# One-element maxima in place of two copies, one GpSimd step moved forward, two sums on ScalarE moved back

**Trace summary.** The page is one execution under the profiler, slowest core; times in us unless marked ns, Lnnn a source line. Parts: engine busy times, 40 slices in busy tenths (PEclk is TensorE's granted clock), DMA queues, the critical chain, the costliest instruction groups (busy, mean ns, idle before and its releaser), DMA issues.

```text
span 742.9 us, 13472 instructions
## 1 busy us (share of the span) xinstructions
PE 724.1 (97%) x4154; PEld 415.0 (56%) x4182; DVE 575.6 (77%) x1235; ACT 488.7 (66%) x680; POOL 301.7 (41%) x341
## 2 busy tenths in 40 slices
PE   8898999999999999999999999999999999999997
PEld 7565576767666676766655444444444444444443
DVE  7799578787777778767777688888888888888874
ACT  3687455556555555654554777888778877887773
POOL 4766455555455655533655132233322332233300
PEclk9999899999999999999999999999999999999999
DMA  9975453444435343446377446655556555655552
GB/s 315 307 265 199 142 187 100 158 136 134 139 130 171 111 160 104 137 117 267 100 258 244 107 121 135 150 145 139 126 142 148 141 131 123 155 147 140 129 100 79
DMA packets 126654, 115.84 MB, mean 156 GB/s; under 512 B 87955, under 2 KB 88979, under 8 KB 126607
## 3 DMA queue, kind: packets, MB, share of 16 engines
q1 hardware_dynamic: 126319, 115.24, 53.1%
q10 hardware_dynamic: 288, 0.00, 0.0%
HBM read 71.70 MB, written 23.07 MB: 128 GB/s over the span
## 4 chain that ended last, share of the span: by engine, by line
PE 82%; DVE 7%; ACT 4%; issue 4%; POOL 3%; DMA 1%; POOLq 0%; DVEq 0%; ACTq 0%
PE bank L886 12%; PE bank L781 12%; PE bank L872 12%; PE bank L870 12%; PE bank L710 11%; PE bank L761 4%; PE bank L725 3%; PE bank L687 3%; PE bank L765 3%; PE bank L690 3%; PE bank L677 2%; PE bank L748 2%; ACT gate L1077 1%; ACT hid L1084 1%; DVE part L1188 1%
## 5 line engine op out<-in xcount | busy, mean ns | idle before, releaser
L872 PE MATMUL bank<-w_tern,xq_b 128*128 128x512 bf16 x512 | 194.0, 379 | 1.5 <-issue 0.7
L870 PE MATMUL bank<-w_tern,xq_b 128*128 128x512 bf16 x497 | 188.3, 379 | 2.3 <-DVE hid L1362 2.3
L987 ACT ACTIVATE probs<-bank 128x512 f32<-128x512 f32 x128 | 66.2, 605 | 105.9 <-PE bank L748 105.9
L886 PE MATMUL bank<-w_tern,hid_t 128*128 128x512 bf16 x499 | 128.1, 379 | 0.7
L1077 ACT ACTIVATE gate<-bank,s_gu 128x512 f32<-128x512 f32 x128 | 86.7, 679 | 53.4 <-PE bank L872 53.2
L1362 DVE TENSOR_TENSOR hid<-bank,gate 128x512 f32<-128x512 f32 x128 | 88.1, 688 | 38.6 <-ACT gate L1077 36.0
L575 POOL TENSOR_TENSOR ve<-mv,consts 128x1 f32<-128x1 f32 x32 | 6.1, 191 | 212.7 <-DVE mv L1237 212.7
L1365 DVE TENSOR_REDUCE hmax<-hid 128x1 f32<-128x512 f32 x128 | 87.8, 686 | 4.4
L870 PEld LDWEIGHTS bank<-w_tern,xq_b 128*128 128x128 bf16 x512 | 50.0, 98 | 70.1 <-issue 12.8
L1084 ACT ACTIVATE hid<-hid,consts,hq 128x1024 f32<-128x1024 f32 x62 | 76.7, 1237 | 14.7 <-DVE hq L1379 14.7
L1188 DVE TRANSPOSE_TENSOR_REDUCE part<-bank 128x16 f32<-128x512 f32 x128 | 80.3, 685 | 6.3 <-PE bank L729 6.3
(11 more groups left out here) (113 smaller groups left out, 1291.1 us busy)
## 6 DMA issues: line engine op xcount, KB each, us to landing
w_abs<-in_w_all SPq DMA_DIRECT2D x24, 512.0 KB, 4.6
w_raw<-in_w_all SPq DMA_DIRECT2D x24, 512.0 KB, 5.1
x_in<-in_x SPq DMA_DIRECT2D x32, 256.0 KB, 3.6
x_res<-in_x SPq DMA_DIRECT2D x32, 256.0 KB, 3.5
x_d<-x SPq DMA_DIRECT2D x32, 256.0 KB, 2.3
xl<-x_d SPq DMA_DIRECT2D x32, 256.0 KB, 2.8
x_b<-x_d SPq DMA_DIRECT2D x32, 256.0 KB, 3.2
out_y<-y_out SPq DMA_DIRECT2D x32, 256.0 KB, 2.0
```

The costliest lines, as they stand in the source:

```text
L870: nc.tensor.matmul(gates[:], xq_b[:, four, c, :], w_tern[:, unit_place(u), c, :], start=(c == 0), stop=(c == KC - 1))
L872: mm_ = nc.tensor.matmul(ups[:], xq_b[:, four, c, :], w_tern[:, unit_place(FU + u), c, :], start=(c == 0), stop=(c == KC - 1))
L886: mm_ = nc.tensor.matmul(YB[two][:], hid_t[:, four, quarter * KC + c, :], w_tern[:, unit_place(2 * FU + quarter), c, :], start=(quarter == ...
```

**Starting point.**

- median of 3 runs: 742.86 us (742.29 to 744.01)
- profiled execution: 744.71 us, span 742.9 us
- TensorE busy: 724.1 us (97%)
- VectorE, ScalarE, GpSimd busy: 575.6, 488.7, 301.7 us
- TensorE busy from 90 to 400 us: 309.00 of 310.00 us
- granted clock, 60 to 70, 70 to 80, 80 to 90, 90 to 400 us: 1.00, 0.74, 0.92, 1.00
- copy of `part` (L1192), 32 times: shortest 194, median 196, longest 1248 ns
- cast to `m_hi` (L1199), 32 times: shortest 180, median 182, longest 492 ns

**Task.**

```python
def reference(x, ctx, mask, Wq, bq, Wk, bk, Wv, bv, Wo, bo, w_gate, w_up, w_down):
    # x 8 x 512 x 512, ctx 8 x 120 x 512, 16 heads of 32
    h = layernorm(x)
    q, k, v = heads(h @ Wq + bq) / sqrt(32), heads(ctx @ Wk + bk), heads(ctx @ Wv + bv)
    a = softmax(where(mask == 0, -1e20, q @ k.T))
    x = x + (a @ v) @ Wo + bo
    h = layernorm(x)
    # bitlinear: activations quantised to 8 bits by their row maximum,
    # weights to -1, 0, 1 by the mean of their absolute values; inner width 2048
    return x + bitlinear(silu(bitlinear(h, w_gate)) * bitlinear(h, w_up), w_down)
```

**Modification.** The copy of `part` and the rounding copy to `m_hi` are each written as a reduction by maximum over an axis of one element, which gives the same values. GpSimd computes `low_att(3)` in slot 4 ahead of the normalised rows of slot 11 and ahead of `residual(0)`, where it stood behind both. ScalarE computes the sums 4 and 5 in slot 1 behind the exponentials and the first `high_wo`, where they stood ahead of the exponentials (sum 4 also ahead of `projected_q` and `turned_x`).

```diff
@@ gpsimd, slot(s)
                 if 2 <= s < 5:
                     low_wo(s - 1)
+                if s == 4:
+                    low_att(3)
                 if s < 5:
                     rstd1_of(s + 7)
                     norm1_apply(s + 7)
...
-                if 0 < s < 31:
+                if 0 < s < 31 and s != 4:
                     low_att(s - 1)
@@ scalar, slot(s)
                 if 1 <= s < CHUNKS // 3:
                     sum_abs(3 * s)
+                if 2 <= s < CHUNKS // 3:
                     sum_abs(3 * s + 1)
                 if 1 <= s < 5:
                     projected_q(s + 1, OX)
                     turned_x(s + 5, PJ)
-                if 1 <= s < CHUNKS // 3:
+                if 2 <= s < CHUNKS // 3:
                     sum_abs(3 * s + 2)
...
                 if s == 1:
                     high_wo(0)
+                if s == 1:
+                    sum_abs(4)
+                    sum_abs(5)
                 if 1 <= s < 4:
                     high_wo(s)
@@ vector, maxima(s) and split_max(s)
-                nc.vector.tensor_copy(part[:, :, 1, :], part[:, :, 0, :]).then_inc(part_out, 1)
+                nc.vector.tensor_reduce(part[:, :, 1, :], part[:, :, 0, :].unsqueeze(3), AX_X, ALU.max).then_inc(part_out, 1)
...
-                nc.vector.tensor_copy(m_hi[:], m_all[:]).then_inc(m_hi_out, 1)
+                nc.vector.tensor_reduce(m_hi[:], m_all[:].unsqueeze(2), AX_X, ALU.max).then_inc(m_hi_out, 1)
```

**Outcome.** New time over old: 0.9907, so faster.

The changed kernel took 736.37 us (median of 4 executions, 736.11 to 737.18), beside 743.1 us before: a ratio of 0.9907, 95% interval 0.9892 to 0.9922. Measured a second time on another occasion, beside 15 executions of the kernel before (median 743.89 us), it took 736.18 us: ratio 0.9895, interval 0.988 to 0.9911. The change saves some 7 us.

What follows compares the result with a forecast made beforehand. The prediction took TensorE to bound the kernel nearly everywhere. Its terms, 5.9 + 0.9 + 0.1 = 6.9 us, were to reach the end almost whole, giving 736.1 us, range 734.8 to 738.4 us.

Steps and rivals of the forecast that it cites:

- The term of 5.9 us for slot 5: Slot 5: with the low part computed first, TensorE's 2.59 us gap and the slow clock go, about 5.9 us.
- The term of 0.9 us for the copies: Slots 1 to 5: reductions are not held up by GpSimd as copies are; TensorE's waits go, about 0.9 us.
- The term of 0.1 us for the sums: Slots 1 and 2: TensorE's 1.0 us wait goes, but ScalarE's slot 2 work is pushed back; only 0.1 us.
- The counter-case: Slot 5: GpSimd delivers spread maxima late, gap and low clock return one product later, 743.0 us; chance within 0.2% 0.035.

**Why the prediction was right, and which of its terms were off.**

The prediction was 736.1 us, a gain of 6.9 us; the kernel took 736.37 us, 6.7 us less than before, and 7.7 us less in the second measurement. In what follows the time of a slot runs from the subtraction of the maxima (`take_max`) in the slot before to that in the slot itself.

**The main cause: TensorE no longer stands idle in slot 5.** It waited 2.59 us there for GpSimd's low part of slot 3, and in the profiled execution the granted clock was 0.74 between 70 and 80 us, with the four products behind the gap at 2.07 us instead of 1.20. With the low part computed first the wait is gone, the clock stays at 1.00, and slot 5 takes 10.23 us instead of 16.02 us. Taking this move alone out of the whole change raised the time from 736.18 to 741.82 us, 5.6 us; putting it alone into the kernel before won 4.1 us by the medians (739.59 against 743.68 us).

**The term of 5.9 us for slot 5 was right for the profile, and too large for about half of the executions.** The step took slot 6, with no gap, as what slot 5 would be, and the profiled slot gained 5.79 us. Its 5.88 us for slot 6 came from the chain and its 11.84 us for slot 5 from the timeline; by the timeline alone slot 6 takes 94.26 - 88.21 = 6.05 us, and the term would have been 5.79 us. It also foresaw the low part about 3 us earlier; seen from the first product of the projection it came 4.1 us earlier (4.66 us behind its start before, 0.56 us after). But the step took the low clock as a sure consequence of the gap. It is not: with the two sums alone moved, the same gap of 2.61 us was followed by products of 1.20 us and slot 5 took 13.11 us. So the gap costs about 2.9 us each time and, when the clock falls behind it, up to 2.9 us more. That the idle time is what lets the clock fall rests on two things. With 2.62 us of throw-away products in the gap the real products ran in 1.20 us behind it and slot 5 took 13.14 us. And over all runs 32 of 69 executions of kernels with the open gap had a mean clock (the granted clock averaged over the execution) of 0.995 or below, against 1 of 22 without it. What decides in a given execution whether it falls stays open. The Trainium skill, page "TensorE: Matmul & The Clock Gate", section "HAM oscillation", has TensorE wait for DMAs, longer than it waits here, and start the next work at half rate each time; the trace agrees in part: behind the gap eight equal products took 1.71 us from start to start of the next, against 0.89 us at the full clock, near the ratio of the levels 1.2 and 2.4 GHz, but this happened in some executions only. The same page of the Trainium skill (Part 1) says of the start of a kernel that the number of matmuls run at the low clock varies from run to run; the executions here vary in a like way, for of 39 of the kernel before 2 had a mean clock of 1.00 (741.46 us) and 21 one of 0.995 (743.66 to 744.82 us).

**The term of 0.9 us for the copies was right in its mechanism and half the size.** The step was that a reduction is not held up by GpSimd as the copy is. With the two reductions alone, slots 2 to 4 took 29.32 us and not 31.32, 2.0 us less. In slot 3 GpSimd's two-operand operation ran from 52.63 to 53.90 us and VectorE's copy, begun at 52.70, ended at 53.95 us; the reduction takes 0.22 us in the same place. Here is the changed kernel in slot 4, VectorE's reduction inside GpSimd's operation:

```profile
61.86 1.28 POOL L559 TENSOR_TENSOR att_lo<-rden,att_hi 128x512 fp32r<-128x512 f32 x1
...
61.92 0.22 DVE L1198 TENSOR_REDUCE part<-part 128x64 f32<-128x64 f32 x1
```

The Trainium skill, page "SBUF — State Buffer", section "Who interferes with whom", says that VectorE in a 2-port mode and GpSimd lock a shared port pair for a whole instruction, and its page "VectorE: DVE Perf Modes", section "The perf-mode tier table", gives such modes to `tensor_copy` but not to `tensor_reduce`. The trace agrees for this pair of operations, but not for every operation of GpSimd: inside one with a single tensor input the copy took 0.20 us (last section). What went wrong was the size. I read the gain from the printed waits, 1.1 us in all, and took one of the three to be in slot 5, where it would go with the gap. That reading was wrong: the waits were 0.16, 0.49 and 0.50 us in slots 2, 3 and 4, and the long copy of slot 5, at 72.83 us, fell into the gap and cost nothing. The waits also run from the modelled end of the matmul before, and understate the loss: in slot 3 the start of the transposition moved by 0.64 us against 0.49 us printed. The prediction also left out the rounding copy, which took 492 ns once, in slot 2, where it always takes 186 to 188 ns as a reduction; and slot 2 gained 0.55 us with the reductions, of which the waits for the copy hold only 0.16.

**The term of 0.1 us for the sums was right in the sum, for a reason partly other than given.** The step was that the wait of 1.0 us goes and that ScalarE, later with its work, takes nearly all of it back. Alone, the moved sums won 1.17 us in slots 2 to 4 and gave nothing back. Beside the reductions they won only 0.18 us: 29.14 us against 29.32 us. In the whole change slot 2 takes 9.35 us and slot 3 10.43 us (with the reductions alone 10.64 and 9.33), for in slot 3 ScalarE, which now does the sums later, sets the pace; the chain of the changed kernel shows it:

```profile
42.22 2.08 ACT w_abs L946 x4
44.30 0.57 ACT q_hi L968
44.87 0.49 ACT xn_hi L954
...
45.38 0.69 DVE xn_lo L1166
```

So the two gains, 2.0 and 1.17 us, overlap by 1.0 us. With the sums alone moved, slot 2 loses its wait but its copy, 0.27 us before, now falls beside GpSimd's operation and takes 1.25 us; and that ScalarE pushes slot 3 back does not show, since that slot was as long before, for its own copy.

**The sum.** At a mean clock of 1.00 the change wins about 5.2 us (741.46 to about 736.2 us): some 3 us of gap and 2.2 us in slots 2 to 4. The median gains 6.7 to 7.7 us because about half of the executions before, those at a mean clock of 0.995, took 2.2 to 3.4 us more; that they lost it behind the gap is seen in the one that was profiled. A term too large by the clock and a term too small by the copies met near the right sum, and that is luck.

**The counter-case did not come, but it was near.** GpSimd was to deliver the spread maxima of slot 5 late, behind the rows and the residual. In the changed kernel they were ready at 75.00 us (73.95 + 1.05) and taken at 75.09 us with the products before them back to back; slot 5 shows no wait of that kind. With the low part alone moved, the cast to `m_hi` was held beside the residual and took 1.30 us, `take_max` waited 0.16 us, and slot 5 took 10.47 us. So the reductions, which the prediction priced only for slots where TensorE waited before, also gave some 0.2 us in slot 5, as far as these two profiles show.

**What to carry to other kernels.**

Price an idle gap of a busy TensorE twice, by itself and by the low clock that may follow, and treat the second part as a chance: one profile shows one outcome, and the mean clock of several executions shows how often it happens. Look among the operations of a slow helper engine for the one that the busy engine needs first, and put it ahead of the others. When a short copy takes a microsecond now and then, look for what the neighbouring engine was doing, and read a gain from start to start, as the printed waits of pipelined matmuls can be too short (0.49 us for 0.64 us here).

**What the runs showed of the hardware that I had not expected.**

The kind of GpSimd operation matters to VectorE's copy. With two-tensor operations it was held until their end (1.25 us instead of 0.20, three times); while GpSimd normalised rows, an operation with one tensor of that size, it was not (kernel before, slot 1):

```profile
31.29 2.08 POOL L539 TENSOR_SCALAR x_in<-x_in,mv,rstd 128x512 f32<-128x512 f32 x1
...
32.22 0.20 DVE L1192 COPY part<-part 128x64 f32<-128x64 f32 x1
```

The same holding met a VectorE operation that is no copy and reads more than one tensor of SBUF. In slot 5 of the changed kernel `mm` took 1.09 us instead of 0.25:

```profile
72.55 1.27 POOL L547 TENSOR_TENSOR x_res<-x_res,bo_sb 128x512 f32<-128x512 f32 x1
...
72.78 1.09 DVE L1210 SCALAR_TENSOR_TENSOR mm<-m_all,is_low,m_hi 128x32 fp32r<-128x32 f32 x1
```

It ended 0.05 us behind GpSimd's operation and cost nothing, since TensorE had other products. And the same gap of 2.6 us led to three different times of slot 5, by whether and when the clock fell: 13.11, 14.76 and 15.96 to 16.02 us.
